# Two graph layers on one core: moving row chunks and three unsplit blocks

## What was changed

Blocks (4,2), (5,3) and (5,1) are used whole; the scaled features of panels 4, 5 and 7, which whole blocks need, are kept in one buffer, `kept_y`, which a panel may overwrite when the whole blocks of the one before it are done. CHUNKS_IN falls from 2, 2 and 4 row chunks in stages 4, 5 and 6 to 1, 1 and 2; the other four are loaded at places 3, 5, 7 and 9 of the last stage's loads. The additions of b0 to the feature panels 4 to 7 move from right behind their scaling into the last stage, and the row sum and the scaling of panel 7 move behind the last stage's splits.

```diff
--- before.py
+++ after.py
@@ -43,8 +43,12 @@
 LATE_ORDER = ("c6 u47 c5 u57 c0 u67 c4 u61 c3 l60 c2 l50 c1 l00 c7 "
               "l40 l61 l51 l30 l01 l20 l41 l10 l31 l70 l21 l11 l71")
 
-LATE_WHOLE = {(LAST, I) for I in (0, 4, 3, 2, 1, 7)}
-CHUNKS_IN = {4: 2, 5: 2, 6: 4}
+LATE_WHOLE = {(LAST, I) for I in (0, 4, 3, 2, 1, 7)} | {(4, 2), (5, 3), (5, 1)}
+
+KEPT = [J for J in range(WHOLE, NP) if any(b[0] == J for b in LATE_WHOLE)]
+CHUNKS_IN = {4: 1, 5: 1, 6: 2}
+
+LAST_CHUNKS_AT = [3, 5, 7, 9]
 
 ADDED = {0: 0, 1: 0, 2: 4, 3: 6, 4: 8, 5: 8, 6: 8}
 SUMMED = [t for t in ADDED if ADDED[t] < NP]
@@ -119,10 +123,12 @@
     for t, count in CHUNKS_IN.items():
         for n in range(count):
             out[t].insert(len(out[t]) - 2 * n, chunks.pop(0))
-    assert not chunks
     here = {(l.J, l.I) for row in out for l in row if l.use}
     late = [u for st in stages[FROM_ROWS:] for u in st] + flow
     out.append([Load(u.J, u.I, None, u) for u in late if u.layer == 1 or (u.J, u.I) not in here])
+    for at in LAST_CHUNKS_AT:
+        out[-1].insert(at, chunks.pop(0))
+    assert not chunks
     return out
 
 
@@ -241,7 +247,7 @@
         part = work[:, :]
         z = work[:, 0:2 * B].rearrange("p (s c) -> p s c", s=2)
         agg = work[:, 2 * B:4 * B].rearrange("p (s c) -> p s c", s=2)
-        fold_f, last_scaled = sb("fold_f", [P, B]), sb("last_scaled", [P, T * F])
+        fold_f, kept_y = sb("fold_f", [P, B]), sb("kept_y", [P, T * F])
         w0_sb, w1_sb = sb("w0_sb", [F, F]), sb("w1_sb", [F, F])
         b0_sb, b1_sb = sb("b0_sb", [P, T * F]), sb("b1_sb", [P, T * F])
         ident = sb("ident", [P, P])
@@ -320,6 +326,10 @@
         def last_projected(k):
 
             return bank[ORDER[2 + k]][:, 0:F]
+
+        def kept_until(J):
+
+            return 1 + max(u.index for u in [u for st in stages for u in st] + flow if u.whole and u.J == J)
 
         def diagonals_before(u):
 
@@ -613,7 +623,10 @@
 
                 vec.wait_ge(x_in[t], 16)
                 vec.wait_ge(dinv_ready, t + 1)
-                y = scaled[:, t, :] if t < WHOLE else fold_f[:, :] if t < LAST else last_scaled[:, :]
+                y = scaled[:, t, :] if t < WHOLE else kept_y[:, :] if t in KEPT else fold_f[:, :]
+                if t in KEPT[1:]:
+                    vec.wait_ge(whole_used, kept_until(KEPT[KEPT.index(t) - 1]))
+                    vec.wait_ge(y_ready, KEPT[KEPT.index(t) - 1] - WHOLE + 1)
                 for k in range(T):
                     last = nc.vector.tensor_scalar(y[:, k * F:(k + 1) * F], feat[:, t, k * F:(k + 1) * F],
                                                    dinv[:, columns(t)][:, k:k + 1], None, ALU.mult)
@@ -630,6 +643,12 @@
                     nc.vector.tensor_tensor(low, y, high.bitcast(f32), ALU.subtract).then_inc(y_ready, 1)
                 if t == 0:
                     vec.wait_ge(consts_in, 80)
+                if t < WHOLE:
+                    add_bias0(t)
+
+            def add_bias0(t):
+                if t >= WHOLE:
+                    vec.wait_ge(y_ready, t - WHOLE + 1)
                 link(nc.vector.tensor_tensor(feat[:, t, :], feat[:, t, :], b0_sb[:, :], ALU.add))
 
             def residual(e, tiles=range(T)):
@@ -757,13 +776,14 @@
                 if n == 0:
                     save_rowsum(LAST - 1)
                     scale_features(LAST - 1)
-                if n == 5:
-                    save_rowsum(LAST)
-                if n == 6:
-                    scale_features(LAST)
+                if 6 <= n < 9:
+                    add_bias0(n - 6 + WHOLE)
                 if not u.whole:
                     lo_use(u, 0)
                     lo_use(u, 1)
+            save_rowsum(LAST)
+            scale_features(LAST)
+            add_bias0(LAST)
             for n, u in enumerate(flow):
                 if n == 2:
                     link(nc.vector.tensor_tensor(scale[:, :], rowsum[:, :], beta_sb[:, :], ALU.add))
@@ -835,7 +855,7 @@
                 pe.wait_ge(block_in[u.load.slot], u.load.arrived)
                 if u.J == u.I:
                     pe.wait_ge(diagonal_ready, diagonals_before(u))
-                y = scaled[:, u.J, :] if u.J < WHOLE else last_scaled[:, :]
+                y = scaled[:, u.J, :] if u.J < WHOLE else kept_y[:, :]
                 for k in range(T):
                     last = nc.tensor.matmul(bank[u.I][:, :], y[:, k * F:(k + 1) * F],
                                             slot_of(u.load.slot)[:, k * B:(k + 1) * B], start=opens(u.I),
```

## The computation

```python
# x: 4096 x 128; adj: 4096 x 4096 (64 MB of f32, not symmetric)
# layer 0
A_hat = A + eye;  deg = sum(A_hat, axis=1);  d = rsqrt(deg)
out = (d[:, None] * A_hat * d[None, :]) @ X @ W.T + b
x = layernorm(x + out)
# layer 1
scale = reciprocal(sum(adj, axis=1) + beta)
agg = adj @ x + beta[:, None] * x
x = layernorm(x + scale[:, None] * agg @ kernel + bias)
```

## Where the time went without the edit

| what | value |
|---|---|
| time, median of 3 | 477.23 us (476.98 to 479.11) |
| profiled execution | 477.97 us, span 476.2 us, clock 0.97 |
| TensorE (PE) busy | 439.8 us, 92% |
| VectorE (DVE) busy | 358.2 us, 75% |
| ScalarE (ACT) busy | 245.5 us, 52% |
| HBM | 159.01 MB read, 338 GB/s over the span |

### One profiled run, no edit

One profiled execution on the slowest core, in us unless ns is written; L12 is line 12 of the kernel. 1 busy time (PEld: TensorE's weight loads), 2 busy tenths in 40 slices (PEclk: granted clock), 3 DMA queues, 4 the chain that ended last, 5 costly groups with the idle time before them and its releaser, 6 DMA issues.

```text
span 476.2 us, 5020 instructions
## 1 busy us (share of the span) xinstructions
PE 439.8 (92%) x1760; PEld 287.4 (60%) x1760; DVE 358.2 (75%) x548; ACT 245.5 (52%) x321; POOL 38.2 (8%) x46
## 2 busy tenths in 40 slices
PE   4688979999998996999999999899999999999994
PEld 0022414344465555566786667678778888888873
DVE  0020618379699799777568779899999998999793
ACT  1000000003447037633557778868979788888871
POOL 1010101010100200020000210100010010101011
PEclk9859989999998998999999999999999999999997
DMA  8999999899995999999758778989999999997001
GB/s 340 414 418 419 423 416 420 319 420 387 421 363 200 404 418 396 408 424 420 301 193 337 276 284 326 350 297 356 365 383 366 396 374 399 355 410 293 22 1 45
DMA packets 24648, 161.43 MB, mean 339 GB/s; under 512 B 2864, under 2 KB 3376, under 8 KB 5552
## 3 DMA queue, kind: packets, MB, share of 16 engines
q1 hardware_dynamic: 23472, 159.15, 84.1%
q10 hardware_dynamic: 1152, 1.97, 1.1%
HBM read 159.01 MB, written 2.10 MB: 338 GB/s over the span
## 4 chain that ended last, share of the span: by engine, by line
PE 59%; DVE 15%; DMA 13%; SPq 4%; issue 4%; ACT 3%; POOL 0%; DVEq 0%; ACTq 0%; POOLq 0%
PE bank L840 14%; PE bank L856 14%; PE bank L858 13%; PE bank L857 13%; DVE work L576 6%; DMA blocks<-adj_in 6%; DMA staging_blocks<-adj_in 5%; DVE low_blocks L583 5%; PE bank L910 2%; DMA blocks<-rows_in 2%; SPq L352 2%; PE bank L873 2%; ACT hi_a L423 2%; DVE low_early L583 1%; PE bank L898 1%
## 5 line engine op out<-in xcount | busy, mean ns | idle before, releaser
L583 DVE TENSOR_TENSOR low_blocks<-blocks,hi_a 128x1024 fp32r<-128x1024 f32 x166 | 197.2, 1215 | 21.5 <-ACT hi_a L423 21.0
L423 ACT ACTIVATE hi_a<-blocks 128x1024 fp32r<-128x1024 f32 x166 | 166.6, 1051 | 41.9 <-PE bank L858 35.1
L856 PE MATMUL bank<-hi_a,hi_x 128*128 128x512 f32 x256 | 103.1, 403 | 2.3 <-DVE low_blocks L583 2.3
L858 PE MATMUL bank<-hi_a,lo_x 128*128 128x512 f32 x256 | 99.8, 390 | 0.0
L857 PE MATMUL bank<-low_blocks,hi_x 128*128 128x512 f32 x256 | 99.7, 390 | 0.0
L840 PE MATMUL bank<-blocks,scaled 128*128 128x512 f32 x200 | 88.2, 594 | 0.0
L840 PEld LDWEIGHTS bank<-blocks,scaled 128*128 128x128 f32 x200 | 37.6, 190 | 43.5 <-issue 42.3
L856 PEld LDWEIGHTS bank<-hi_a,hi_x 128*128 128x128 f32 x256 | 48.1, 188 | 16.3 <-DVE low_blocks L583 5.9
L857 PEld LDWEIGHTS bank<-low_blocks,hi_x 128*128 128x128 f32 x256 | 48.1, 188 | 10.1 <-issue 1.0
L858 PEld LDWEIGHTS bank<-hi_a,lo_x 128*128 128x128 f32 x256 | 48.1, 188 | 10.2
L856 PE MATMUL bank<-hi_a,hi_y 128*128 128x512 f32 x104 | 45.9, 441 | 7.2 <-DVE low_early L583 4.0
(11 more groups left out here) (98 smaller groups left out, 373.1 us busy)
## 6 DMA issues: line engine op xcount, KB each, us to landing
blocks<-adj_in SPq DMA_DIRECT2D x120, 1024.0 KB, 6.0
early_blocks<-adj_in SPq DMA_DIRECT2D x12, 1024.0 KB, 14.7
staging_blocks<-adj_in SPq DMA_DIRECT2D x5, 1024.0 KB, 11.0
blocks<-rows_in SPq DMA_DIRECT2D x5, 1024.0 KB, 8.6
late_y_blocks<-adj_in SPq DMA_DIRECT2D x4, 1024.0 KB, 6.1
feat<-x_in SPq DMA_DIRECT2D x8, 256.0 KB, 13.0
out<-work ACTq DMA_DIRECT2D x7, 256.0 KB, 3.6
late_y_blocks<-rows_in SPq DMA_DIRECT2D x1, 1024.0 KB, 16.6
```

What stands on the lines that cost most here:

```text
L423: nc.scalar.activation(hi_a[:, half % NHI, :], slot_of(u.load.slot)[:, h * HALF:(h + 1) * HALF], ACT.Copy).then_inc(hi_ready, 1)
L583: nc.vector.tensor_tensor(low_of(u.load.slot)[:, here], slot_of(u.load.slot)[:, here], hi_a[:, half % NHI, :].bitcast(f32), ALU.subtract). ...
L856: nc.tensor.matmul(dst[:, :], hf, ha, start=start and kk == 0, stop=False)
L858: last = nc.tensor.matmul(dst[:, :], lf, ha, start=False, stop=done)
```

## A guess before measuring

The prediction took VectorE and the loads, not TensorE alone, to bound the stretch changed. Of 8.1 us idle 6 go, of 3.4 us slow clock 2, less 2.1: about 6 us off 477.2, forecast 471.3 us, range 467.0 to 475.3.

## Timing with the edit

The edit cost 1.7% of the run time.

| | before | changed |
|---|---|---|
| time, median of 4 runs each | 477.59 us (476.98 to 479.11) | 486.51 us (484.79 to 486.88) |
| profiled execution | 477.97 us, span 476.2 us, clock 0.97 | 486.88 us, span 485.1 us, clock 0.95 |

The changed kernel is slower: ratio 1.0167, 95% interval 1.0136 to 1.0197, or 8.9 us. The forecast was 471.3 us, with a range of 467.0 to 475.3.

A forecast was written before the change was run, and what follows sets the result against it.

The forecast's parts named there:

- the unsplit blocks and fewer chunks take about 6 us off ahead of the last stage: Three splits and four chunks leave the stages of panels 4 to 6: about 6 us off 477.2 us.
- 6 of 8.1 us of idle time: TensorE idles 3.4 us from 130 to 158 us and 4.7 us from 174 to 203 us; 6 should go.
- 2 of 3.4 us of slow clock: TensorE's clock averages 0.94 in those two windows, worth 1.7 us in each; 2 us should come back.
- 2.1 us for longer matmuls: On TensorE an unsplit block takes 3.43 us, a split one 2.72 us; three cost 2.1 us more, on the path.
- what is won ahead of 203 us "should be carried to the end": TensorE has no hole from 203 us on in the windows shown, so gains ahead of it should reach the end.
- the two splits fewer of this stage as VectorE time won: In the stage of panel 6, each split removed saves VectorE two subtractions of 1215 ns, 2.4 us.
- the four chunks come back as 10 us of loading into free bandwidth: In the last stage: 10 us of loading, where the DMA share is only 0.50 from 236 to 251 us.
- the 11.56 us landing of a chunk: The chain of waits before the change holds one chunk's landing of 11.56 us, at 162.31 us.
- The rival named: Panel 7's late row sum delays its scaled features, TensorE hole about 10 us, 481 us; chance of slower 0.06.

## Afterwards

### Why the prediction was wrong

The forecast was 471.3 us with a chance of 0.85 for faster; the time is 486.51 us, against 477.59 us before.

The words used below: block (J,I) multiplies feature panel J for output I. A split block needs a high part from ScalarE, then a low part from VectorE. VectorE also adds up the blocks of row 6 and folds the sum, and TensorE finishes it with eight short matmuls, the "row sum". A row chunk is 1 MB of row 7, which ScalarE adds up.

**Main cause, shown.** The changed kernel has an 11.57 us hole of TensorE ahead of the sum of row 6, and takes 3.44 us more behind it. ScalarE's program has the sum of the first moved row chunk ahead of the high part of block (4,6); the chunk is issued at 186.13 us and ScalarE stands 10.11 us for it. VectorE's program has the low part of (4,6) ahead of the last addition of row 6 and stands 11.79 us. The hole needs both orders, and changing either one took it away: with the four late chunk sums two blocks further back on ScalarE the kernel took 471.45 us, and with only VectorE's two low parts put behind the fold of row 6 it took 478.44 us. VectorE's order shows no harm once ScalarE's sums are moved. ScalarE's order still costs 7 us with VectorE's mended: TensorE then waits 3.43 us for (4,6) and 1.55 us for (6,6), whose high parts stand behind chunks.

**The step that the unsplit blocks and fewer chunks take about 6 us off ahead of the last stage: right.** The forecast took 6 of 8.1 us of idle time and 2 of 3.4 us of slow clock, less 2.1 us for longer matmuls. TensorE reached the sum of row 6 at 195.95 us instead of 202.15 us, 6.20 us earlier. Up to there its idle time fell from 8.1 to 1.9 us, and about 1.7 of the 3.4 us of slow clock came back (the clock was 0.98, 0.93 and 1.00 in the stretches from 130, 158 and 174 us, before 0.94, 1.00 and 0.92). With the hole taken away by moving ScalarE's sums, the kernel was 5.96 us faster than the one before (471.45 against 477.41), with the terms shifted: 3.3 us of idle time left from 130 to 203 us and a clock of 1.00 throughout. The forecast's sum lumped the chunks in with the splits; the split is what counts: with the chunks moved, their sums further back and the three blocks split, the kernel took 477.32 us, no different from before.

**The step that failed: that what is won ahead of 203 us "should be carried to the end".** It was carried only to 195.95 us. The step was read from TensorE's full windows of the kernel before (17.00 of 17.00 us busy from 203 to 220 us). That they were full rested on an order of VectorE and ScalarE that the change altered without naming it. The forecast counted the two splits fewer of this stage as VectorE time won, 2.4 us each; they also pulled the two next splits ahead of the last addition and the fold. There VectorE wasn't short of time but waited 11.79 us, a wait for which the forecast had no term.

**The step that the four chunks come back as 10 us of loading into free bandwidth: wrong in kind.** They were issued from 186.13 to 203.92 us, where the DMA share was 1.00 and 0.95, and not from 236 us on, where the kernel before had 0.50. Even so the loading as such cost nothing that shows: with the chunks moved, their sums further back and the three blocks split the kernel took 477.32 us. What a moved chunk brings is a place in ScalarE's program, where it waits for a load: 9.64 us from issue to use for this one. The forecast had named the 11.56 us landing of a chunk in the chain of the kernel before, and used it only as something that is removed.

**The rival named was the wrong one.** It was the row sum of panel 7, late ahead of the late order, a hole of about 10 us and 481 us. The size of the hole was near (11.57 us), which is luck, as the place was not: TensorE is busy 16.00 of 16.00 and 15.00 of 15.00 us from 220 to 251 us. The row that waited was row 6, which shares nothing with the moved chunks but the queue.

**It isn't the moved chunks alone.** With the chunks left in their old places and the blocks unsplit the kernel took 483.18 us; with VectorE's low parts of blocks (4,5), (4,6) and (5,6) put behind the folds there it took 472.51 us. There the low parts moved back were (4,5), which waited 2.29 us, and (4,6) and (5,6), which didn't wait but took 4.7 us ahead of the fold. With the chunks moved and the blocks split the kernel took 479.35 us. So the unsplit blocks, which bring the gain, are also the larger share of the loss, through VectorE's order. In the changed kernel the new order of ScalarE gives back 15.1 us (486.51 to 471.45) and that of VectorE 8.1 us (to 478.44).

ScalarE and VectorE are described in the Trainium skill, "TensorE: Matmul & The Clock Gate", section "Architectural detail: the array is 16× 32×32, not 1× 128×128", as strict first-in, first-out queues. The trace agrees: block (4,6) lay in memory, since VectorE had added it into row 6 before the block after next, (6,6), which it added at 183.97 us; yet ScalarE idled 10.11 us from 185.7 us on and didn't take it.

The clock: in the hole the granted clock averages 0.72, and from 207.52 to 215.00 us 0.52, so nearly all of that stretch is at 1.2 GHz, after TensorE had done nothing for 11.57 us. Matmuls there start 0.42 to 0.43 us apart (210.25, 210.67 us); at 2.4 GHz the kernel before has 12 of them in 2.72 us, 0.227 us each. From the first matmul of a split at 209.25 us to the thirteenth at 214.51 us it takes 5.26 us, 2.5 us more than at the higher clock. That is most of the 3.44 us; the other 0.9 us lie in the row sum, which starts 1.73 us ahead of that matmul, before 0.81 us. Section "Wait — 56ns, not 53.3ns?" of the same page of the Trainium skill has 426.7 ns and 215.7 ns between starts of 512 columns. The trace agrees at the lower clock; at the higher one these splits take 0.227 us, and that is the figure to count with here.

Left open: how much of the row sum's 0.9 us is the lower clock, and which part of ScalarE's order costs the 1.9 us that moving the chunks alone costs. They went when the four late sums were moved further back as well (477.32 us). The trace of the slower one has one more hole of 0.80 us ahead of (6,6) and a slower stretch from 158 to 174 us (clock 0.89), but no run took these away one by one.

### What to carry to other kernels

Where one loop deals out work to an in-order engine by "one pending item behind each step", taking items out moves all later ones forward; list each engine's order before and after such a change, and check for every item moved forward what its producer stands behind. A load that is moved must be priced as the place where its consumer waits for it, not only as bandwidth. A stretch without holes in the old trace says nothing of whether a gain ahead of it is carried through, if the change alters the order of the engines that feed it.

### What the runs showed of the hardware

Holes of the same size did and didn't cost clock. The kernel before has holes of 1.03, 1.47 and 2.19 us around 180 us and a clock of 0.94 from 174 to 203 us; with the chunks moved, their sums later and the blocks split, the holes are 1.06, 1.51, 2.23 and 1.50 us there and the clock is 1.00:

```profile
174.00:203.00 29.00, 22.70 (x88) 15.12 (x87) 25.59 (x22) 16.21 (x16) 0.00 (x0) 1.00 0.99 393
```

Both are of one execution each. The mean clocks of all executions overlap, 0.960 to 0.979 for the kernel before and 0.956 to 0.978 for this one, so it isn't shown that the change, and not the single execution, made the difference. So the 2 us of clock that the forecast expected back were as much luck as gain: they can go without any hole going. One more, on the loads: a chunk fewer in the stage of row 5 started hardly any other load sooner. From 130 to 158 us the core moved 241 GB/s instead of 292. One block was issued at 141.25 instead of 144.17 us, and the next again at 153.40 us, before 153.49, since its slot comes free by an addition of VectorE: SyncE, which issues the loads, stood 11.8 us for that, before 9.0. The chunk that was taken out had been loaded in time that the next blocks could not use.
